# Chunked selective scan: both transposes of a chunk in one go, a bank for the scores, and exponent differences on four quarters of the array

**Trace summary.** How to read it: one execution, slowest core, us unless ns; L and a number is a source line. 1 busy time by engine, 2 the same in 40 slices (tenths; PEclk the granted TensorE clock), 3 DMA queues, 4 the chain that set the end, 5 groups by cost and what they waited for, 6 DMA issues and landing times. The chain is left out here.

```text
span 1067.3 us, 31531 instructions; the slowest of 8 cores (1057.0 to 1067.3 us)
## 1 busy us (share of the span) xinstructions
PE 897.4 (84%) x12794; PEld 761.9 (71%) x12794; DVE 640.7 (60%) x1073; ACT 515.7 (48%) x1072; POOL 504.1 (47%) x543
## 2 busy tenths in 40 slices
PE   2199999497997896899985189999999999999297
PEld 1177777497997794588775178888888888887176
DVE  1622222001213672688898468888888888898495
ACT  2134444253343331577986345555555555554375
POOL 2310000000000503566451379999999989899350
PEclk9999999698897896999998589999999999999599
DMA  9356687768841200134365745456665766662782
GB/s 181 80 176 180 196 188 191 226 161 212 220 135 24 87 1 9 69 95 148 121 186 145 189 108 139 130 159 181 190 183 154 188 185 182 175 186 81 203 217 60
DMA packets 150678, 158.59 MB, mean 149 GB/s; under 512 B 72037, under 2 KB 144437, under 8 KB 148598
## 3 DMA queue, kind: packets, MB, share of 16 engines
q1 hardware_dynamic: 144998, 140.96, 49.2%
q10 hardware_dynamic: 5536, 15.61, 5.4%
HBM read 96.91 MB, written 65.25 MB: 152 GB/s over the span
## 5 line engine op out<-in xcount | busy, mean ns | idle before, releaser
L1726 ACT ACTIVATE sc_e<-sc_ps_diff 128x336 f32<-128x336 f32 x224 | 89.2, 448 | 163.3 <-PE sc_ps_diff L1605 163.0
L1643 PE MATMUL sc_ps_yd<-sc_xdt,sc_m 64*56 64x32 f32 x5376 | 161.7, 214 | 3.9 <-issue 2.3
L1643 PEld LDWEIGHTS sc_ps_yd<-sc_xdt,sc_m 64*56 64x56 f32 x5376 | 148.6, 128 | 18.6 <-issue 5.1
L105 POOL TENSOR_TENSOR mo_gl<-space,mo_gh 96x1344 fp32r<-96x1344 f32 x1 | 4.4, 4417 | 231.6 <-ACT mo_gh L698 231.6
L1515 POOL TENSOR_TENSOR sc_xdd<-sc_xdt,sc_ecum 128x384 f32<-128x384 f32 x112 | 100.3, 896 | 22.9 <-ACT sc_ecum L1718 8.2
L655 DVE TENSOR_TENSOR space<-tp_ps_tp,space 96x448 f32<-96x448 f32 x42 | 23.5, 613 | 138.6 <-PE tp_ps_tp L610 137.8
L1506 POOL TENSOR_TENSOR sc_xdt<-sc_u 128x384 f32<-128x384 f32 x112 | 94.4, 843 | 23.6 <-PE sc_ps_yd L1643 21.7
L645 ACT COPY tp_o<-tp_ps_op 56x896 f32<-56x896 f32 x36 | 59.4, 1650 | 89.8 <-PE tp_ps_op L600 89.8
L1795 DVE TENSOR_TENSOR sc_m<-sc_e,sc_ps_misc 128x672 f32<-128x672 f32 x112 | 94.3, 842 | 9.9 <-PE sc_ps_misc L1612 9.9
L1524 POOL TENSOR_TENSOR sc_kept<-sc_state,sc_ecum 128x384 f32<-128x384 f32 x112 | 93.8, 838 | 0.0
L916 POOL TENSOR_TENSOR si_u<-si_u,si_part 128x448 f32<-128x448 f32 x56 | 66.4, 1186 | 47.3 <-ACT si_part L1001 41.9
(11 more groups left out here) (224 smaller groups left out, 2336.8 us busy)
## 6 DMA issues: line engine op xcount, KB each, us to landing
sc_u<-u SPq DMA_DIRECT2D x112, 178.5 KB
y<-sc_y SPq DMA_DIRECT2D x56, 168.0 KB
first<-sc_y SPq DMA_DIRECT2D x52, 168.0 KB
sc_first<-first SPq DMA_DIRECT2D x52, 168.0 KB
so_y<-y SPq DMA_DIRECT2D x22, 336.0 KB, 9.3
toeplitz<-tables SPq DMA_DIRECT2D x56, 126.0 KB
gated_w<-pr_xo SPq DMA_DIRECT2D x56, 126.0 KB
gated_h<-pr_xo SPq DMA_DIRECT2D x56, 126.0 KB
```

The costliest lines, as they stand in the source:

```text
L1643: ins = pe.matmul(yd_ps[half * HALF:half * HALF + SIDE, cols], m_[P][rows, h], xdt[P][rows, cols], start=True, stop=True)
L1726: act.activation(e[n % NE][:, hs].rearrange("p h q -> p (h q)"), diff_ps[:, half, 0:HALF_E], ACT.Exp).then_inc(e_ready, 1)
```

**Starting point.**

| what | value |
|---|---|
| time, median of 3 runs | 1074.77 us (1072.73 to 1080.44) |
| profiled execution | 1069.15 us, span of its slowest core 1067.3 us |
| spans of the 8 cores | 1057.0 to 1067.3 us |
| busy over the span | PE 84%, weight loads 71%, DVE 60%, ACT 48%, POOL 47% |
| first and last exponent difference (L1602) | 616.2 us and 981.3 us |
| 780 to 860 us | PE 78.52 busy, DVE 69.22, ACT 40.71, POOL 72.38, granted clock 1.00 |
| first issue of the `spread` DMA | 609.3 us |
| longest wait of TensorE before L1602 | 9.0 us, for that DMA, once |
| longest idle time of ACT | before L1726: 163.3 us in 224 exponentials, for PE's L1605 |

**Reference program.**

```python
dA = jnp.transpose(dtc, (0, 1, 3, 2)) * A[None, None, :, None]
Acum = jnp.cumsum(dA, axis=-1)
diff = Acum[..., :, None] - Acum[..., None, :]
Lmat = jnp.where(tri, jnp.exp(diff), 0.0)
xdt = xc * dtc[..., None]
Y_diag = jnp.einsum('bcqhn,bcshn,bchqs,bcshp->bcqhp', Cc, Bc, Lmat, xdt)
decay_last = jnp.exp(Acum[..., -1:] - Acum)
states = jnp.einsum('bcqhn,bchq,bcqhp->bchpn', Bc, decay_last, xdt)
chunk_decay = jnp.exp(Acum[..., -1])
...
S, prev = cd[..., None, None] * S + st, S      # from chunk to chunk
...
Y_off = jnp.einsum('bcqhn,bchpn,bchq->bcqhp', Cc, prev, jnp.exp(Acum))
y = (Y_diag + Y_off)
```

**Modification.**

- The transposes of B and C of both pairs of a chunk are made one behind the other, into one bank (`turn_ps`), once in two units, and three ScalarE copies take both out instead of three for each.
- The scores have a bank of their own (`score_ps`) for both pairs; the scores of a unit now wait until the unit before has been weighed.
- Exponent differences: the second half of the heads reads the other 64 rows of the array than the first half. Before, each step used the two quarters on the diagonal, in four steps (two to a half of the heads); now the four quarters each have one matmul of the mask (`own`, `unseen`) and one of the pieces. One semaphore step signals both halves.
- For that the pieces lie ordered by half of the heads, a second, crossed copy of `cut` is made by two more DMAs (at the next unit), `spread` is filled by four DMAs instead of two, and the rates are copied in two instructions instead of one.
- `bct` has 2 buffers of both pairs instead of 4 of one.

```diff
-            def turn(n):
-                P, c = unit(n)
-                wait_loaded(pe, n)
-                done(pe, m_ready, n - PAIRS)
-                pe.transpose(misc_ps[P][:, 0:128], buffer(bz, n).rearrange("p t n -> p (t n)"), ident[:]).then_inc(turned[P], 1)
+            ACROSS = ((0, 0), (0, 1), (1, 0), (1, 1))
+            def turn(c):
+                after(pe, bct_ready, c)
+                for P in range(PAIRS):
+                    wait_loaded(pe, c * PAIRS + P)
+                    ins = pe.transpose(turn_ps[:, P * 128:(P + 1) * 128], buffer(bz, c * PAIRS + P).rearrange("p t n -> p (t n)"), ident[:])
+                ins.then_inc(turned, 1)
...
-                pe.wait_ge(spread_in[g % 2], (g // 2 + 1) * 2 * 16)
-                for half in range(2):
-                    after(pe, e_ready, 2 * n + half - 1)
-                    hs = slice(half * HALF_HEADS, (half + 1) * HALF_HEADS)
-                    for d in range(2):
-                        not_seen = unseen[part(d)].unsqueeze(1).to_broadcast([HALF, HALF_HEADS, SIDE])
-                        pe.matmul(diff_ps[d * HALF:d * HALF + SIDE, half, 0:HALF_E], own[part(d)], not_seen, start=True, stop=False)
-                    for d in range(2):
-                        rows = slice(d * HALF, d * HALF + ROWS)
-                        ins = pe.matmul(diff_ps[d * HALF:d * HALF + SIDE, half, 0:HALF_E], cut[g % 2][rows, x], spread[g % 2][rows, hs, x], start=False, stop=True)
-                    ins.then_inc(differed, 1)
+                pe.wait_ge(spread_in[g % 2], (g // 2 + 1) * SPREADS * 16)
+                after(pe, e_ready, 2 * n)
+                for half, d in ACROSS:
+                    at = d ^ half
+                    not_seen = unseen[part(at), half].unsqueeze(1).to_broadcast([HALF, HALF_HEADS, SIDE])
+                    pe.matmul(diff_ps[d * HALF:d * HALF + SIDE, half, 0:HALF_E], own[part(at)], not_seen, start=True, stop=False)
+                for half, d in ACROSS:
+                    at = (d ^ half) * HALF
+                    rows, hs = slice(at, at + ROWS), slice(half * HALF_HEADS, (half + 1) * HALF_HEADS)
+                    ins = pe.matmul(diff_ps[d * HALF:d * HALF + SIDE, half, 0:HALF_E], (cut, crossed)[half][g % 2][rows, x], spread[g % 2][rows, hs, x], start=False, stop=True)
+                ins.then_inc(differed, 1)
             def scores(n):
                 P, c = unit(n)
-                done(pe, bct_ready, n)
+                pe.wait_ge(bct_ready, c + 1)
+                done(pe, m_ready, n - 1)
...
-                if n + 2 < UNITS:
-                    turn(n + 2)
+                if n % PAIRS == 0 and n + PAIRS < UNITS:
+                    turn(n // PAIRS + 1)
...
             def spread_pieces(g):
                 act.wait_ge(cut_ready, g + 1)
                 act.wait_ge(patterned, 2)
-                after(act, differed, (g - 1) * GROUP * 2)
+                after(act, differed, (g - 1) * GROUP)
+                for half in range(2):
+                    for d in range(2):
+                        at = (d ^ half) * HALF
+                        hs = slice(half * HALF_HEADS, (half + 1) * HALF_HEADS)
+                        mine = slice(d * HALF + half * HALF_CUT, d * HALF + (half + 1) * HALF_CUT)
+                        act.dma_start(spread[g % 2][at + CUT_ROWS:at + ROWS, hs], cut[g % 2][mine]).then_inc(spread_in[g % 2], 16)
+            def cross_pieces(g):
                 for d in range(2):
-                    to = slice(d * HALF + CUT_ROWS, d * HALF + ROWS)
-                    act.dma_start(spread[g % 2][to], cut[g % 2][d * HALF:d * HALF + CUT_ROWS]).then_inc(spread_in[g % 2], 16)
+                    here, over = d * HALF, (1 - d) * HALF
+                    act.dma_start(crossed[g % 2][over:over + ROWS], cut[g % 2][here:here + ROWS]).then_inc(spread_in[g % 2], 16)
-            def take_turned(n):
+            def take_turned(c):
+                act.wait_ge(turned, c + 1)
+                done(act, off_ready, (c - AHEAD) * PAIRS + 1)
+                from_both = lambda rows, tokens: turn_ps[rows, 0:PAIRS * 128].rearrange("p (u t) -> p u t", u=PAIRS)[:, :, tokens]
+                act.copy(bct[c % AHEAD][:, 0], from_both(slice(0, 128), slice(0, 128)))
+                act.copy(bct[c % AHEAD][part(0), 1], from_both(part(1), slice(0, 128)))
+                act.copy(bct[c % AHEAD][part(1), 1, :, part(1)], from_both(part(0), part(1))).then_inc(bct_ready, 1)
...
             def exponentials(n):
+                act.wait_ge(differed, n + 1)
+                done(act, m_ready, n - NE)
                 for half in range(2):
-                    act.wait_ge(differed, 2 * n + half + 1)
-                    done(act, m_ready, n - NE)
...
                     if n % GROUP == 3:
                         spread_pieces(g + 1)
+                    if n % GROUP == 4:
+                        cross_pieces(g + 1)
```

More of the change, by code:

```diff
@@ L1202, in __init__ @@
     def __init__(self, S):
-        self.all = S.sb("scan_masks", [128, SUMS * 128 + 2 * SIDE + 2 * HEADS + 2])
+        self.all = S.sb("scan_masks", [128, SUMS * 128 + 3 * SIDE + 2 * HEADS + 2])
         self.loaded = S.sem("scan_masks_in")
         at = SUMS * 128
-        self.own, self.unseen = (self.all[:, at + k * SIDE:at + (k + 1) * SIDE] for k in range(2))
-        at += 2 * SIDE
+        self.own, self.unseen = self.all[:, at:at + SIDE], self.all[:, at + SIDE:at + 3 * SIDE]
+        at += 3 * SIDE
         self.pattern, self.one_row = (self.all[:, at + k * HEADS:at + (k + 1) * HEADS] for k in range(2))
@@ L1272, in scans @@
         ROWS = CUT_ROWS + PIECES
+        HALF_CUT = CUT_ROWS // 2
+        SPREADS = 6
         spread = S.sb2("spread", [128, HEADS, GROUP, SIDE], dtype=BF16)
@@ L1275, in scans @@
         first_piece, second_piece, beyond_first = S.sb("first_piece", [128, GQ], BF16), S.sb("second_piece", [128, GQ], BF16), S.sb("beyond_first", [128, GQ])
-        own, unseen = (S.sb(n, [128, SIDE], BF16) for n in ("own", "unseen"))
+        own, unseen = S.sb("own", [128, SIDE], BF16), S.sb("unseen", [128, 2, SIDE], BF16)
+        crossed = S.sb2("crossed", [128, GROUP, SIDE], dtype=BF16)
         NE, E_AHEAD = 3, 2
@@ L1279, in scans @@
         m_ = S.sb2("m", [128, HEADS, SIDE])
-        AHEAD = 4
-        bct = S.sb2("bct", [128, 2, 128], AHEAD)
+        AHEAD = 2
+        bct = S.sb2("bct", [128, 2, PAIRS, 128], AHEAD)
         ecum = S.sb2("ecum", [128, SUMS, GROUP, HEADS])
@@ L1293, in scans @@
         along_ps = cum_ps
-        misc_ps = [S.ps(f"misc{P}", [128, 512]) for P in range(PAIRS)]
+        turn_ps, score_ps = S.ps("turn", [128, 512]), S.ps("score", [128, 512])
         os_ps = S.ps("os", [128, 2, 512])
@@ L1297, in scans @@
         yd_ps = S.ps("yd", [128, 512])
-        G = 128
         warm, blank = S.sem("warm"), S.sem("blank")
@@ L1309, in scans @@
         ds_in, d_sum, skipped, first_blank, rates_blank, visited = (S.sem(n) for n in ("ds_in", "d_sum", "skipped", "first_blank", "rates_blank", "visited"))
[L1310 to L1313, removed]
+        turned, bct_ready = S.sem("turned"), S.sem("bct_ready")
+        (xdt_ready, xdd_ready, m_ready, off_ready, toff_ready, kept_ready,
+         st_ready, s_ready, yd_ready, y_ready, g_ready) = (
+            S.sem2(n) for n in ("xdt_ready", "xdd_ready", "m_ready", "off_ready", "toff_ready", "kept_ready",
+                                "st_ready", "s_ready", "yd_ready", "y_ready", "g_ready"))
         ahead.stage(S)
@@ L1427, in load_rates @@
                 after(sp, summed, g - 1)
-                after(sp, copied, g - 1)
+                after(sp, copied, 2 * (g - 1))
                 c = g * CHUNKS
@@ L1578, in sums_along @@
             def sums_along(g):
-                pe.wait_ge(copied, g + 1)
+                pe.wait_ge(copied, 2 * (g + 1))
                 if g < 2:
@@ L1595, in differences @@
                 pe.wait_ge(cut_ready, g + 1)
-                pe.wait_ge(spread_in[g % 2], (g // 2 + 1) * 2 * 16)
-                for half in range(2):
-                    after(pe, e_ready, 2 * n + half - 1)
-                    hs = slice(half * HALF_HEADS, (half + 1) * HALF_HEADS)
-                    for d in range(2):
-                        not_seen = unseen[part(d)].unsqueeze(1).to_broadcast([HALF, HALF_HEADS, SIDE])
-                        pe.matmul(diff_ps[d * HALF:d * HALF + SIDE, half, 0:HALF_E], own[part(d)], not_seen, start=True, stop=False)
-                    for d in range(2):
-                        rows = slice(d * HALF, d * HALF + ROWS)
-                        ins = pe.matmul(diff_ps[d * HALF:d * HALF + SIDE, half, 0:HALF_E], cut[g % 2][rows, x], spread[g % 2][rows, hs, x], start=False, stop=True)
-                    ins.then_inc(differed, 1)
+                pe.wait_ge(spread_in[g % 2], (g // 2 + 1) * SPREADS * 16)
[9 more added lines that the diff above has]
+                ins.then_inc(differed, 1)
             def scores(n):
                 P, c = unit(n)
```

(33 more changed lines are left out.)

**Estimate beforehand.** TensorE's time per unit counts first, but GpSimd's 3.11 us a unit limits the gain. 1074.8 - 13 + 4 (3 us start, 1 us stalls) made 1065.8; predicted 1065.5 us, between 1055 and 1077.

**Effect.** The edit cost 1.4% of the run time.

The changed kernel took 1089.34 us (median of 4 runs, 1086.01 to 1092.46) against 1073.75 us before: a ratio of 1.0145, 95% interval 1.0119 to 1.0171. The profiled execution took 1086.01 us (1069.15 before), with core spans of 1062.8 to 1084.2 us. Over the four runs the mean core took 1075.2 us, where in three other sets of runs of the kernel before it took 1063.6 to 1065.8; so some 10 of the 15.6 us are in the mean core, and the rest is a larger spread between the cores. Executions in which one half of the cores ran longer at a lower mean clock, which happened with the kernel before too, are left out of all ratios and means.

A forecast was written before the change was run, and what follows sets the result against it.

The forecast's parts named there:

- the four quarters stream side by side: TensorE's exponent differences: two steps on four quarters do the work of four, saving 0.29 us a unit.
- The saving on TensorE's work: TensorE in the scans: 0.29 us a unit from differences, 0.07 from paired transposes, 40 us in all.
- GpSimd would leave 13 us of gain: Scans: GpSimd's own work needs about 3.11 us a unit, so only 0.11 to 0.13 a unit is gained, about 13 us.
- the new wait of the scores for the weighing: TensorE before the scores: the wait hits only units in which VectorE is late; no separate size given.
- late pieces cost 1 us in all: TensorE before the differences, once in eight units: stalls where the crossed copy lands later, 1 us in all.
- the way to the slower side: Crossed copy lands some 7 us after issue, 13 groups stall up to 2 us: 1083 us; slower by over 1%, 0.15.
- the 4 us left: Crossed copy of the pieces, once in eight units: about 4 us remain before it is read.
- The start was put at 3 us: Before the first difference: the DMA issues and the landing take about 3 us longer.

**Why the prediction was wrong.**

**The cause of the outcome.** The change made the kernel 1.45% slower, some 15.6 us. Two of its parts did that, and each shows when the other is taken away. The kernel with the four-quarter differences alone, and with no DMA of their pieces from the third group on, took 0.9978 of the time before. Adding the paired transposes and the scores' bank brought 1.0057; adding the six DMAs a group on top brought 1.0145, the whole change. In the other order the two steps are 0.9978, 1.0045 and 1.0145. So the DMAs cost 0.7 to 0.9 points (7 to 9 us) and the transposes and scores 0.8 to 1.0 (8 to 11 us); the interval of each ratio is about 0.3 to 0.4 points to a side, so that of such a difference is 0.4 to 0.5. Against them stood a gain of 0.2 points from halving the steps of the differences, which is within its uncertainty. For what was saved on TensorE came back as idle time: with the four-quarter differences alone and no DMA of their pieces, its work in the scans was 20 us less than before (330 against 350), its idle time 16 us more (21.8 against 5.9), and it ran 8.5 us more at half the clock.

**That the four quarters stream side by side was right.** Four matmuls start together, and from the first of them to the transposes behind the differences 0.41 us pass instead of 0.68. The saving on TensorE's work was put at 40 us and was less: taking idle time and half of the time at the half clock off the scans of the changed kernel (362.9 us, of which 32.8 idle and 15.6 at half clock) leaves 322 us of work at full clock, against 350 before. That is 28 us, of which the differences alone gave 20, where 33 were counted for them.

**That GpSimd would leave 13 us of gain was the step that failed.** The prediction took TensorE's time, took GpSimd's average of 3.11 us a unit for the floor, and expected the smaller of the two savings. But GpSimd didn't become the floor. It was busy for 91% of the scans before and after, and for at most 93% in any of the kernels tried, and waited there for TensorE for 16.0 us before and 17.4 us after, so the room that it had was not used up. Nor did room for it help: with the skip term and the addition of the first visit's result left out of both kernels it was busy for 76%, and the changed kernel, even with no piece DMAs, was no faster than the kernel before (0.9930 and 0.9932). What took the gain were TensorE's own waits. Those for other engines rose from 2.5 to 12.4 us in the 323 us looked at, and those that end just behind an instruction packet (told below) from 2.8 to 10.5.

No average shows this, as the engines bound the units by turns. With only the transposes and scores changed, VectorE's chain (two additions, the fade, the state) runs from one output to the next read of the state in one unit of two and holds it at 3.09 us in the first half of the scans; in the other TensorE does. The paired transposes fall into the second sort there, so what they take from one unit brings nothing and what they add to the other counts: such a pair of units went from 6.0 to 6.2 us. In the whole change the same pair takes 5.4 us by its medians, with VectorE's second addition at 0.68 us where it was 0.96 (one core, 640 to 790 us), so this chain explains the transposes and scores by themselves; in which units they cost their 8 to 11 us in the whole change is not shown. That the new wait of the scores for the weighing would matter little was right: before the scores TensorE stood for 2.2 us in all from 632 to 960 us on the slowest core.

In a group of eight units of the first half without a wait of TensorE behind a packet or a DMA and at full clock (25.7 us against 26.4) the change is faster by 0.7 us, and by some 0.3 in the second half; if every group were so quiet, that would be some 6 us. Only 8 of 96 groups were.

**That late pieces cost 1 us in all was wrong by far.** TensorE stood 5.6 us a core before the differences in the stretch looked at, and the seventh unit of each group of eight, in which the next group's pieces are first read, went from 3.06 to 3.87 us. Leaving the crossed copy out from the third group on brought 1.0145 down to 1.0068, 8 us. This is the way to the slower side that the prediction named, at 1083 us; it priced it at 17 us, twice what it cost, and took it for unlikely, although the only landing that the trace showed, some 7 us at the start, was longer than the 4 us left. The price doesn't follow from its own bound either: 13 stalls of up to 2 us are up to 26 us. The last crossed DMA of the group shown was issued by 750.3 us and its matmuls began at 753.9.

**Two terms were missing: instruction supply and the clock.** TensorE stands still in the middle of runs of matmuls that wait for nothing. These stops end 1.1 to 1.75 us behind the landing of a 16 KB packet on the instruction queue, and all stops with that timing rose from 2.8 to 10.5 us a core. With VectorE's and GpSimd's work shortened and no piece DMAs, so that single units could be as short as 2.3 us, they rose to 24.3 us. That the stops are waits for instructions is read from this timing; no run took the packets away. The granted clock fell to the lower level for 15.6 us a core where it had for 1.4; at half the clock that is an estimated 7 us more. The slowest core, which sets the metric, had some 34 us of it and scans of 371 us, while a core that never fell had 358.

But the clock is not the main cause. The four-quarter differences alone, with no piece DMAs, spent 9.9 us a core at the lower clock and took 0.9978. And with TensorE given back the 0.29 us a unit that the quarters had saved, by making the mask matmuls three times, the time at the lower clock fell only to 11.5 us and the ratio rose to 1.0283.

**The start was put at 3 us and cost half of it.** From the first issue of a piece DMA to the first difference it took 8.4 us before and 9.9 us after, means of the cores.

**The books.** Over the scans of the mean core TensorE's work fell by 28 us, its idle time rose by 27 us (5.9 to 32.8) and the slow clock added 7 us; that makes 6 us more, which is what these scans show (356.9 to 362.9). The slowest cores of the two profiled executions are 16.9 us apart: 5.0 us of it came before the third unit, 13.2 us in the scans, and 1.4 us were won behind them. Of the 5.0 us the start can explain the 1.5 us above; the code ahead of the scans, which the change doesn't touch, ended 3 us later in the mean core of this one execution. How far the waits behind packets come from the shorter units, and how far from how busy the DMA engines were, stays open. The number of instructions alone doesn't make them: with 7% more of them for TensorE, in the run with the mask matmuls made three times, they were 11.7 us instead of 10.5.

**What to carry to other kernels.**

Where one engine is 98% busy and two others 88 to 91%, don't take the gain as the gap between averages: write down, for each kind of unit, the chain that ends last, and see into which kind the moved work falls. Here the engine taken for the floor was no busier after the change than before it. Before a new operand comes by DMA, look for the landing time that the trace does show (here 7 us at the start), and count from the last issue to the first use. And work taken off a nearly full TensorE can come back as its waits for other engines, as waits just behind instruction packets and as time at the lower clock, so look at the mean and the median of a unit; where they part, single long units are the matter.

**What the runs showed of the hardware.**

TensorE's instruction stream comes in packets of 16,384 bytes, about one in 5 us in the scans. In the kernel before, whose eight units take 26.1 us by their medians, waits behind a packet were 0.9% of the time; in the changed kernel without the skip term, the first visit's addition and the piece DMAs, at 23.8 us, they were 7.5%. The longest was 3.2 us. The Trainium skill, page "Runtime: NRT & Kernel Launch", section "Instruction fetch mechanics", calls the cost of crossing such a block mostly hidden; the kernel before agrees with its 0.9%, and the waits of the lightest kernel, if they are this cost, don't.

The granted clock is 1.00 or 0.5 and nothing between in these records, in agreement with the Trainium skill, page "TensorE: Matmul & The Clock Gate", section "What's actually happening", which names two levels. On the slowest core it fell at 726.9 us, after TensorE had stood for 1.23 us before the differences at 724.76, and at 0.5 two units took 4.60 and 4.78 us that take 2.91 and 3.83 at the same places of an earlier group. The matmuls of the part within the chunk started 46 ns apart in the mean at 0.5 on that core, and 26 ns apart at 1.00.

GpSimd and VectorE lengthen each other. VectorE's second addition, both of whose operands lie in SBUF, took 0.69 us where no GpSimd instruction ran beside it for more than 0.3 us, in both kernels; beside GpSimd's multiply of the inputs it took 1.02 us before and 0.79 us after. The multiply took 0.85 us beside that addition before and 0.98 us after, and 0.84 us without it. The Trainium skill, page "GPSIMD Engine Reference", section "Specifications", says that the two share their SBUF interfaces, with contention for VectorE instructions that have two SBUF inputs; which of them is held up more changed with the change of the kernel here.
